# Low frequencies in the spare rows of the inverse transform, row squares from the variance, weight copies in another order

**Profile.** How to read it: one execution, slowest core, us unless ns; L and a number is a source line. 1 busy time by engine, 2 the same in 40 slices (tenths; PEclk the granted TensorE clock), 3 DMA queues, 4 the chain that set the end, 5 groups by cost and what they waited for, 6 DMA issues and landing times.

```text
span 667.4 us, 14125 instructions
## 1 busy us (share of the span) xinstructions
PE 550.8 (83%) x4005; PEld 514.2 (77%) x4005; DVE 502.3 (75%) x1303; ACT 374.2 (56%) x879; POOL 310.5 (47%) x457
## 2 busy tenths in 40 slices
PE   3778999989999753212499999999999999999971
PEld 2667888877888642012499999999999999999971
DVE  2657867777777454799167778888898988889983
ACT  3465796788886824102255555556666666656651
POOL 0031562445434422109454444447676766553644
PEclk9879997999997975555699999999999999999995
DMA  9140315135054021020000000001111111000100
GB/s 242 46 116 1 101 48 149 47 99 147 22 125 115 5 58 34 5 16 0 22 18 18 22 20 18 19 19 34 33 35 34 39 34 36 27 26 9 34 24 33
DMA packets 50012, 32.23 MB, mean 48 GB/s; under 512 B 14128, under 2 KB 47488, under 8 KB 49952
## 3 DMA queue, kind: packets, MB, share of 16 engines
q1 hardware_dynamic: 45008, 21.92, 13.1%
q0 software_dynamic: 4224, 8.75, 4.7%
q10 hardware_dynamic: 720, 0.82, 0.4%
HBM read 22.78 MB, written 8.69 MB: 47 GB/s over the span
## 4 chain that ended last, share of the span: by engine, by line
PE 45%; DVE 3%; issue 2%; POOL 1%; ACT 0%; DMA 0%; DVEq 0%; POOLq 0%; SPq 0%
PE ps L1174 21%; PE ps L1192 11%; PE ps L1182 7%; PE ps L1193 4%; DVE xs L1363 1%; PE ps L1206 1%; DVE h L1346 0%; DMA xs<-rows_dram,idx 0%; ACT hh L1267 0%; POOL out_dram L1147 0%; DVE y L1321 0%; DVE bn L1295 0%; POOL xs L1143 0%; DVEq L1363 0%; DVE yb L1319 0%
## 5 line engine op out<-in xcount | busy, mean ns | idle before, releaser
L1174 PE MATMUL ps<-wts,xh 128*128 x624 | 167.8, 333 | 0.4 <-issue 0.4
L1192 PE MATMUL ps<-wts,hh 114*128 (+1 forms) x468 | 119.6, 341 | 4.0 <-DVE xs L1363 3.4
L1363 DVE SCALAR_TENSOR_TENSOR xs<-ps,xs 128x128 f32 x312 | 108.3, 347 | 17.5 <-DVE xs L1363 11.6
L1156 POOL TENSOR_TENSOR xl<-xT,xh 127x128 fp32r<-127x128 f32 x156 | 68.5, 459 | 106.7 <-ACT xh L1248 106.6
L1174 PEld LDWEIGHTS ps<-wts,xh 128*128 128x128 f32 x624 | 113.3, 193 | 0.8 <-issue 0.7
L1193 PE MATMUL ps<-wts,hl 114*128 (+1 forms) x468 | 104.9, 224 | 0.0
L1174 PE MATMUL ps<-wts,xl 128*128 x312 | 100.7, 323 | 0.0
L1259 ACT ACTIVATE sg<-ps 128x684 f32<-128x684 f32 x78 | 57.9, 743 | 74.9 <-PE ps L1174 74.9
L1267 ACT ACTIVATE hh<-ps 114x768 fp32r<-114x768 f32 x78 | 63.4, 812 | 57.0 <-PE ps L1182 57.0
L1192 PEld LDWEIGHTS ps<-wts,hh 114*128 114x128 f32 (+1 forms) x468 | 89.1, 190 | 8.0 <-issue 8.0
L1193 PEld LDWEIGHTS ps<-wts,hl 114*128 114x128 f32 (+1 forms) x468 | 90.6, 194 | 0.0
(11 more groups left out here) (226 smaller groups left out, 1061.3 us busy)
## 6 DMA issues: line engine op xcount, KB each, us to landing
xt<-_attn_hidden_states_dram SPq DMA_DIRECT2D x8, 512.0 KB, 7.1
xres<-_attn_hidden_states_dram SPq DMA_DIRECT2D x8, 512.0 KB, 6.7
rows_dram<-x1s SPq DMA_DIRECT2D x8, 512.0 KB, 5.4
st<-in_L_ffn_W_dram SPq DMA_DIRECT2D x16, 171.0 KB
st<-in_L_ffn_Wg_dram SPq DMA_DIRECT2D x8, 171.0 KB
stl<-in_L_ffn_Wg_dram SPq DMA_DIRECT2D x8, 171.0 KB
stl<-in_L_ffn_W_dram SPq DMA_DIRECT2D x8, 171.0 KB
xs<-rows_dram,idx POOLq DMA_INDIRECT x64, 2.6
```

The costliest lines, as they stand in the source:

```text
L1156: v.tensor_tensor(xl[0:D - 1, i % 2, u, :], xT[0:D - 1, bass.ds(off[u], P)], xh[0:D - 1, i % 2, u, :].bitcast(F32), ALU.subtract).then_inc ...
L1174: mm = pe.matmul(ps[:, 2 * w + u, 0:HF], a[:, t % 2, u, :], wflat[:, bass.ds(w1[u] + (b + w * HF), HF)], start=(k == 0), stop=(k == 2))
L1192: pe.matmul(ps[:, 6 + u, 0:2 * D], hh[0:n, t % 2, u, k, :], w2flat[0:n, bass.ds(at, 2 * D)], start=(k == 0), stop=False)
L1363: v.scalar_tensor_tensor(out=row, in0=ps[:, 6 + u, k * D:(k + 1) * D], scalar=xsflat[:, bass.ds(off[2 + u], 1)], in1=row, op0=ALU.mult, op ...
```

**Old kernel.**

| | before |
|---|---|
| median of the runs | 670.14 us |
| profiled execution, its own time | 669.25 us |
| span of the profile | 667.4 us |
| PE / PEld / DVE / ACT / POOL busy | 550.8 / 514.2 / 502.3 / 374.2 / 310.5 us |
| 135 to 160 us: PE / DVE / ACT / POOL busy of 25 us | 22.43 / 18.54 / 19.70 / 11.34 us, clock 1.00 |
| 160 to 185 us: PE / DVE / ACT / POOL busy of 25 us | 23.76 / 18.59 / 21.01 / 12.09 us, clock 1.00 |
| one pass, from the L441 at 137.91 us to the one at 163.37 us | 25.46 us |
| forward transforms (L357), first and last | 17.1 us, 197.3 us |
| squares on ACT (L575), 60 to 260 us | 64 of 294 ns, 63 accumulator reads of 186 to 190 ns |
| DMA in the first 20 us | 213 GB/s, busy share 0.80 |

**Task.**

```python
chunks = x.reshape(B, nc, C, D)                  # B=8, nc=16, C=64, D=128
Xh = jnp.fft.rfft(chunks, axis=2)                # 33 frequencies
X_low, X_high = Xh[:, :, :4, :], Xh[:, :, 4:, :]
A_low = complex(attn(X_low.real), attn(X_low.imag))        # 16 heads, HD=64, block causal
H_r, H_i = conv(X_high.real), conv(X_high.imag)            # 7 taps, gelu, 128x128
g = sigmoid(chunks.mean(axis=2) @ gate_w.T)[:, :, None, :]
A_high = complex(H_r * g, H_i * g) + X_high
A_low_fused = alpha * A_low + (1.0 - alpha) * X_low
Y = jnp.fft.irfft(concatenate([A_low_fused, A_high], axis=2), n=C, axis=2)
x1 = layernorm(x + Y)
# phase 2, for every row of x1:
d2 = sum(xs * xs) + sum(centroid * centroid) - 2.0 * (xs @ centroid.T)
# top 2 of sqrt(d2) -> expert FFNs, weighted sum, layernorm
```

**Change tried.** Within the program, four things change.

1. The low frequencies take the 28 rows of a `VT` tile pair that the high ones leave free. The attention output is computed transposed (channels on the partitions), VectorE writes its blend with `xln` into `VT` in two instructions, and the inverse transform is one matmul for each half. The `low` tables (128 x 1024 float32), their load, the eight matmuls of a pass with them and the two transposing matmuls for `xln` are gone.
2. TensorE's order in a pass: the output projection (`owT`) goes ahead of the pointwise matmuls, the first four transposes of `x1s` ahead of those of `VT`, which now wait for the blend.
3. The rows' sums of squares are computed as 128 times the variance times the squared reciprocal deviation (the mean is gone by then), in three small GpSimd instructions, in place of eight ScalarE squares with accumulator reads.
4. The copies of the experts' weights into `wts` go ahead of the Vs evictions on ScalarE and ahead of `Pb` on GpSimd.

```diff
-    parts["high"] = high
+        for f in range(LOW):
+            high[C + 2 * HI + c * LOW + f, c * C + n] = (2 if f else 1) / C * np.cos(2 * np.pi * f * n / C)
+            if f:
+                high[2 * HR + c * (LOW - 1) + f - 1, c * C + n] = -2 / C * np.sin(2 * np.pi * f * n / C)
+    parts["inv"] = high
...
-    low = np.zeros((P, TB, P))
-    for j in range(TB):
-        for c in range(2):
-            for f in range(LOW):
-                row = (2 * j + c) * LOW + f
-                low[row, j, c * C + n] = (2 if f else 1) / C * np.cos(2 * np.pi * f * n / C)
-                if f:
-                    low[LT + row, j, c * C + n] = -2 / C * np.sin(2 * np.pi * f * n / C)
-    parts["low"] = low.reshape(P, TB * P)
...
-            sp.dma_start(cs[:, early:], g["cst1"][:, early:]).then_inc(s["late_in"], 16)
...
                 if Y:
+                    pe.wait_ge(s["ot_ev"], 2 * t)
+                    for n in range(2 * NKV):
+                        mm = pe.matmul(ps[:, 6, 0:P], owT[:, n // 2, n % 2, :], OT[:, n // 2, n % 2, :, :].rearrange("p i t -> p (i t)"),
+                                       start=(n == 0), stop=(n == 2 * NKV - 1))
+                    mm.then_inc(s["a_done"], 1)
                     pe.wait_ge(s["gelu_done"], 2 * t)
                     if X:
...
+                if T:
+                    pe.wait_ge(s["v_ev"], 2 * (t + 1) if X else 2 * B)
+                    pe.wait_ge(s["lg_ev"], t - 2)
+                    pe.wait_ge(s["x1_done"], TB * (t - 1))
+                    turned(0)
...
                 if Y:
-                    pe.wait_ge(s["ot_ev"], 2 * t)
+                    pe.wait_ge(s["al_done"], t)
                     for h in range(2):
                         pe.wait_ge(s["vg_done"], 2 * (t - 1) + h + 1)
                         for j in range(4):
                             mm = pe.transpose(ps[:, 2 + h, j * P:(j + 1) * P], VT[:, 4 * h + j, :, :].rearrange("p i f -> p (i f)"), ident)
                         mm.then_inc(s["vt_done"], 1)
...
+                    turned(1)
+                if X:
+                    pe.matmul(ps[:, 6, P:P + NC], pwT[:, 2, :], XL[:, 0, 0, 0:LT:LOW], start=True, stop=True).then_inc(s["mean_done"], 1)
...
-                    pe.wait_ge(s["ot_ev"], 2 * t)
-                    for n in range(2 * NKV):
-                        mm = pe.matmul(ps[:, 6, 0:P], OT[:, n // 2, n % 2, :, :].rearrange("p i t -> p (i t)"),
-                                       owT[:, n // 2, n % 2, :], start=(n == 0), stop=(n == 2 * NKV - 1))
-                    mm.then_inc(s["a_done"], 1)
-                if T:
-                    turned(1)
-                if Y:
-                    pe.wait_ge(s["al_done"], t)
-                if X:
-                    pe.matmul(ps[:, 6, P:P + NC], pwT[:, 2, :], XL[:, 0, 0, 0:LT:LOW], start=True, stop=True)
-                    for i in range(2):
-                        mm = pe.matmul(ps[i * LT:(i + 1) * LT, 6, 2 * P:3 * P], XL[:, i, 0, :], ident, start=True, stop=True)
-                    mm.then_inc(s["xln_done"], 1)
-                if Y:
-                    if not T:
-                        pe.wait_ge(s["late_in"], 16)
                     for h in range(2):
                         pe.wait_ge(s["vs_ev"], 2 * (t - 1) + h + 1)
-                        for j in range(4):
-                            pe.matmul(ps[:, 2 + h, j * P:(j + 1) * P], low[:, 4 * h + j, :], AL[:, :], start=(j == 0), stop=False)
-                        pe.matmul(ps[:, 2 + h, :], high, Vs[:, 4 * h:4 * h + 4, :].rearrange("p j d -> p (j d)"),
-                                  start=False, stop=True).then_inc(s["z_done"], 1)
+                        pe.matmul(ps[:, 2 + h, :], inv, Vs[:, 4 * h:4 * h + 4, :].rearrange("p j d -> p (j d)"),
+                                  start=True, stop=True).then_inc(s["z_done"], 1)
...
-                    act.wait_ge(s["sq_done"], TB * (t - 2))
                     for j in range(TB):
                         nc.scalar.activation(x1s[:, j, :], xres[:, j, :], ACT.Identity, bias=nmr[:, j:j + 1], scale=y0[:, j:j + 1]).then_inc(s["x1_done"], 1)
+                if X:
+                    act.wait_ge(s["wsub_done"], t + 1)
+                    e = bass.ds(t, 1)
+                    nc.scalar.activation(wts[:, e, 0:2 * HF].rearrange("p a h -> p (a h)"), st[:, 0:2 * HF], ACT.Copy).then_inc(s["whi_done"], 1)
+                    nc.scalar.activation(wts[0:HG + 1, e, W2:WE].rearrange("p a (k w d) -> p (a k) w d", k=3, w=2)[:, :, 0, :], st2[:, :, :],
+                                         ACT.Copy).then_inc(s["whi_done"], 1)
...
-                if T:
-                    act.wait_ge(s["x1_done"], TB * (t - 1))
-                    for j in range(TB):
-                        nc.scalar.activation(xsq[:, j, :], x1s[:, j, :], ACT.Square, accum_out=sq[:, bass.ds((t - 2) * TB + j, 1)]).then_inc(s["sq_done"], 1)
-                if X:
-                    act.wait_ge(s["wsub_done"], t + 1)
-                    e = bass.ds(t, 1)
-                    nc.scalar.activation(wts[:, e, 0:2 * HF].rearrange("p a h -> p (a h)"), st[:, 0:2 * HF], ACT.Copy).then_inc(s["whi_done"], 1)
-                    nc.scalar.activation(wts[0:HG + 1, e, W2:WE].rearrange("p a (k w d) -> p (a k) w d", k=3, w=2)[:, :, 0, :], st2[:, :, :],
-                                         ACT.Copy).then_inc(s["whi_done"], 1)
-                    act.wait_ge(s["xln_done"], t + 1)
...
-                    act.wait_ge(s["xln_done"], t + 1)
+                    act.wait_ge(s["xl_done"], 4 * (t + 1))
                     if Y:
                         act.wait_ge(s["al_done"], t)
                     else:
                         act.wait_ge(s["prep_al"], 2)
-                    nc.scalar.activation(xln[:, :], ps[:, 6, 2 * P:3 * P], ACT.Copy, scale=al[:, 0:1]).then_inc(s["xln_ev"], 1)
+                    nc.scalar.activation(xln[:, :, :], XL[:, :, 0, :], ACT.Copy, scale=al[:, 0:1]).then_inc(s["xln_ev"], 1)
...
                         ins.then_inc(s["vg_done"], 1)
+                    dve.wait_ge(s["a_done"], t)
+                    dve.wait_ge(s["xln_ev"], t)
+                    for i, (first, n) in enumerate(((2 * HI, LOW), (2 * HR, LOW - 1))):
+                        ins = v.scalar_tensor_tensor(out=VT[:, :, 1 - i, first:C].rearrange("p j (c f) -> p j c f", c=2),
+                                                     in0=ps[:, 6, i * LT:(i + 1) * LT].rearrange("p (j c f) -> p j c f", c=2, f=LOW)[:, :, :, LOW - n:LOW],
+                                                     scalar=al[:, 0:1],
+                                                     in1=xln[:, i, :].rearrange("p (j c f) -> p j c f", c=2, f=LOW)[:, :, :, LOW - n:LOW],
+                                                     op0=ALU.mult, op1=ALU.subtract)
+                    ins.then_inc(s["al_done"], 1)
...
-                if Y:
-                    dve.wait_ge(s["a_done"], t)
-                    if T:
-                        dve.wait_ge(s["z_done"], 2 * (t - 1))
-                    dve.wait_ge(s["xln_ev"], t)
-                    v.scalar_tensor_tensor(out=AL[:, :], in0=ps[:, 6, 0:P], scalar=al[:, 0:1], in1=xln[:, :],
-                                           op0=ALU.mult, op1=ALU.subtract).then_inc(s["al_done"], 1)
...
+                    if T:
+                        dve.wait_ge(s["sq_done"], t - 1)
...
+                    pool.wait_ge(s["whi_done"], 2 * (t + 1))
+                    e = bass.ds(t, 1)
+                    v.tensor_tensor(wts[:, e, 2 * HF:4 * HF].rearrange("p a h -> p (a h)"), st[:, 0:2 * HF],
+                                    wts[:, e, 0:2 * HF].rearrange("p a h -> p (a h)").bitcast(F32), ALU.subtract).then_inc(s["wlo_done"], 1)
+                    w2 = wts[0:HG + 1, e, W2:WE].rearrange("p a (k w d) -> p (a k) w d", k=3, w=2)
+                    v.tensor_tensor(w2[:, :, 1, :], st2[:, :, :], w2[:, :, 0, :].bitcast(F32), ALU.subtract).then_inc(s["wlo_done"], 1)
...
+                    pool.wait_ge(s["newton"], 15 * (t - 1) + 13)
                     v.tensor_tensor(nmr[:, :], c0[:, :], ya[:, :], ALU.subtract).then_inc(s["rstd_done"], 1)
-                if X:
-                    pool.wait_ge(s["whi_done"], 2 * (t + 1))
-                    e = bass.ds(t, 1)
-                    v.tensor_tensor(wts[:, e, 2 * HF:4 * HF].rearrange("p a h -> p (a h)"), st[:, 0:2 * HF],
-                                    wts[:, e, 0:2 * HF].rearrange("p a h -> p (a h)").bitcast(F32), ALU.subtract).then_inc(s["wlo_done"], 1)
-                    w2 = wts[0:HG + 1, e, W2:WE].rearrange("p a (k w d) -> p (a k) w d", k=3, w=2)
-                    v.tensor_tensor(w2[:, :, 1, :], st2[:, :, :], w2[:, :, 0, :].bitcast(F32), ALU.subtract).then_inc(s["wlo_done"], 1)
+                    pool.wait_ge(s["rstd_done"], t)
+                    v.tensor_tensor(ya[:, :], y0[:, :], y0[:, :], ALU.mult).then_inc(s["newton"], 1)
```

(84 more changed lines are left out.)

**Outcome.** The kernel now needs 1.3% less time.

| | before | after |
|---|---|---|
| median of the runs | 670.99 us (669.39 to 672.36, 4 runs) | 661.54 us (659.98 to 664.51, 4 runs) |
| ratio after / before | | 0.9872 (0.9831 to 0.9913) |
| profiled execution, its own time, and its span | 669.25 us, 667.4 us | 664.51 us, 662.7 us |
| first matmul of the experts in the profile | 329.6 us | 324.8 us |

The kernel is 9.4 us faster by the medians; 663 was forecast, 653 to 669. In 11 later runs the changed kernel took 662.83 us beside 668.62, a ratio of 0.9917 (0.9881 to 0.9953). The first expert matmul comes 4.8 us earlier and the span is 4.7 us shorter, so the gain lies ahead of the experts. (The medians take in every execution. The ratios leave out the slow ones, over 1.5% above the fastest of the same kernel: one of the 11 here.)

The account below looks back on a forecast made before the run. TensorE was taken to bound the full passes, working 22.4 to 23.8 of 25 us. Gains of 4 us in seven passes, 1 to 2 us in the last two and about 1 us at the start sum to 7: 663 us, range 653 to 669.

Parts of the forecast that it names:

- 2.7 us in a pass: TensorE in a full pass: about 2.3 us of matmuls removed plus the 0.67 us wait gone, some 2.7 us back.
- the later exponentials: ScalarE in a full pass: exponentials about 2.2 us later, delaying sum, reciprocal and VectorE's residual, leaving 0.6 us gained.
- the gain of 4 us: Full passes: the next pass's first transposes start 0.6 us earlier, 4 us in seven passes.
- ScalarE's eight squares off the path: ScalarE, after the exponentials: about 2.3 us a pass leaves, but where the others do not wait for it.
- The strongest way to end slower: Every pass: later exponentials, two VectorE blends and ScalarE weight copies push the residual another 1.5 us back, about 674 us.
- the last two passes: Last two passes, which have no exponentials: 1 to 2 us gained from the matmuls and the squares.
- The 1 us for the smaller load at the start: Kernel start: 0.5 MB fewer loaded while the DMA is 80% busy, about 1 us gained.

**Why the prediction was right in its time, and what it had wrong.**

**The cause.** As far as the runs show, the gain comes mainly from the experts' weights leaving VectorE's way, not from the removed matmuls. Before, GpSimd subtracted one part of the experts' weights from another whenever their DMA landed, late in the pass, beside VectorE's convolution. Where the two met, a convolution step took 1.93 us instead of 0.60, VectorE's blend of the attention output with the low frequencies came late, and TensorE waited 2.00 us for it instead of 0.67. The old kernel with only this subtraction cut to 8 of 684 columns, and all other instructions as they were, had a ratio of 0.9890 (0.9854 to 0.9926); the whole change had 0.9872 and 0.9917. At the same mean granted clock, 0.914 to 0.915, the old kernel took 668.5 and 668.7 us and the one without the subtraction 658.7 and 661.9, so the clock does not explain it.

In the changed kernel the weight copies come earlier, and so do the loads behind them. GpSimd's subtraction follows its steps for the normalization without waiting for a DMA (154.21 to 155.84 us in the pass that began at 144.79), mostly while VectorE sits idle for 3.19 us. In one pass it still met the convolution (six steps took 5.45 us instead of 4.04), ahead of such an idle time. In neither profile of the changed kernel does TensorE wait in any pass for the tile with the blend.

Two things are not shown. One is the number of meetings: the profile of the old kernel has three, of which one cost time, 1.3 us; that the timed executions had more is concluded from the run without the subtraction, whose 7 to 10 us at equal clock would be five to seven of them (an estimate from these numbers). The other is that the changed kernel gains by just this. It is read from its traces; the run that would come nearest, with the weight copies alone put back, had a ratio of 0.9943 (0.9914 to 0.9973), but it also loads ScalarE between the gelus and the next pass.

**The pass.** The prediction said that TensorE would save 2.7 us in a pass but that the later exponentials would leave 0.6. At full clock the pass fell from 25.46 to 24.86 us, so both the chain and its size were right: the next pass's first transposes wait 0.95 us for VectorE's residual, and that for the last reciprocal.

**The matmuls.** The prediction took those 0.6 us, times seven, as the gain of 4 us. That step failed. With eight matmuls put back into the changed kernel, the pass at full clock was 25.43 us, and the kernel took 661.16 us beside 662.83 us for the changed one on the same chip (ratios 0.9892 and 0.9917, each to within 0.5%). The shorter pass did not arrive as time: in both profiles of the changed kernel every second pass had a stretch at the lower of the two levels of the clock, a pass of 26.48 us, so that two passes took 51.34 us, against 50.86 for two at 25.43 and 50.92 for two of the old kernel at full clock. With the matmuls back the loop had one such stretch in one profile and none in the other. Why the clock falls more often in the shorter pass was not tried.

**The squares.** The prediction had ScalarE's eight squares off the path, since they come behind the exponentials. In the old order they are: moved alone they gave 0.9983 (0.9955 to 1.0011). In TensorE's new order (output projection ahead of the pointwise matmuls) they are not, since the gelus end later and the first evictions of the next pass stand behind them: with the squares put back on ScalarE the ratio was 0.9978 (0.9955 to 1.0002), which is 4 to 7 us of loss beside 0.9917 and 0.9872 for the whole change. So the parts hold only together. The matmuls and the new order without the moves on ScalarE and GpSimd took 677.09 us, ratio 1.0101; the moves without the new order 677.58 us, ratio 1.0139, because GpSimd's copies then fall on the convolution in every pass, ahead of a blend that TensorE waits for. In the changed kernel they fall there as well (two steps take 2.12 us, not 1.31), but the blend is already done.

**The strongest way to end slower** named the later exponentials, VectorE's two blends and the weight copies on ScalarE, with 1.5 us more in a pass. A danger of that size was real, 1.93 us in a pass, but it came from the copies on GpSimd, and the new order avoids it.

**The ends.** For the last two passes the prediction counted 1 to 2 us. From the transposes of the softmax rows (`Pb`) in pass 8 to the first transposes of pass 9 the time fell from 31.56 to 29.74 us, which agrees. The 1 us for the smaller load at the start is not to be seen: the first forward transform began at 17.09 us before, and at 17.82 and 16.58 us in two profiles after.

The sum, 7 us, met a measured 9.4 (and 5.8 in the later runs), but its largest term, the 4 us, did not arrive, and the largest real one was not in it. That the number came out is luck.

**What to carry to other kernels.**

An instruction that starts when a DMA lands has no fixed place in a pipeline. Look at what the engine beside it does at all the places where it can start. Before calling a pass typical, compare the durations of its instructions with their medians over the passes. When several parts of a change are meant for one bound, try each alone and each left out: here two halves that were 1.0% and 1.4% slower made a whole that was 1% faster. Before counting a pass shortened on TensorE as gain, read the granted clock of several passes.

**What the runs showed of the hardware.**

- A VectorE operation with two SBUF inputs that met a GpSimd subtraction of 128x684 float32 took 1.80 to 1.96 us instead of 0.59 to 0.64: 1.2 to 1.3 us on top, of the other's 1.64 us.
- The granted clock fell from 1.00 to its other level for a stretch in every second pass of the changed kernel, where TensorE was busy 22.2 of the 24.9 us of the pass ahead of it and waited 1.23 us at most. It fell in no pass between 60 and 235 us of the kernel with only squares and copies moved, busy 24.2 of 27.4 us with a wait of 2.60 us. What makes the difference was not tried. The Trainium skill ("TensorE: Matmul & The Clock Gate", section "What's actually happening") lists two states of the clock gate, 1.2 and 2.4 GHz; the slices of 3 us that lie wholly in such a stretch show 0.50, which agrees.
